# Local attention with score tiles of a strip's own seven rows, and seven value products a head on GpSimd

**Profile.** One profiled execution on the slowest core, in us unless ns is written; L12 is line 12 of the kernel. 1 busy time (PEld: TensorE's weight loads), 2 busy tenths in 40 slices (PEclk: granted clock), 3 DMA queues, 4 the chain that ended last, 5 costly groups with the idle time before them and its releaser, 6 DMA issues.

```text
span 1797.0 us, 60281 instructions
## 1 busy us (share of the span) xinstructions
PE 1435.7 (80%) x25001; PEld 704.2 (39%) x25001; DVE 1434.3 (80%) x1975; ACT 1051.5 (59%) x1883; POOL 1187.3 (66%) x860
## 2 busy tenths in 40 slices
PE   4999999999999999936887869777786876867745
PEld 2656666666666666610222212212221221213322
DVE  4776777777777777769999998999989899995924
ACT  3446777777777777735555747466574656543300
POOL 5334555555555555500999899999999999995700
PEclk9568999999999999956898998999999899997868
DMA  8702010202015101060225133252312422026079
GB/s 334 278 11 55 18 54 18 54 18 54 18 49 87 54 18 54 18 165 7 56 51 128 29 75 78 50 129 51 88 49 59 115 51 67 22 68 247 21 289 390
DMA packets 106860, 156.12 MB, mean 87 GB/s; under 512 B 71362, under 2 KB 83650, under 8 KB 100034
## 3 DMA queue, kind: packets, MB, share of 16 engines
q1 hardware_dynamic: 106690, 153.60, 29.2%
HBM read 81.92 MB, written 65.20 MB: 82 GB/s over the span
## 4 chain that ended last, share of the span: by engine, by line
PE 39%; POOL 27%; DVE 16%; issue 12%; ACT 2%; SPq 1%; DMA 1%; DVEq 0%; POOLq 0%
POOL arena L800 20%; PE PS L1312 6%; PE PS L1471 5%; PE PS L1321 5%; PE PS L1337 5%; POOL arena L811 4%; DVE arena L1104 4%; PE PS L1289 4%; DVE arena L1100 4%; PE PS L1281 4%; PE PS L1494 3%; PE PS L1300 2%; PE PS L1351 2%; DVE arena L1211 2%; PE PS L1419 2%
## 5 line engine op out<-in xcount | busy, mean ns | idle before, releaser
L800 POOL TENSOR_TENSOR arena<-arena 128x2016 f32<-128x2016 f32 (+2 forms) x168 | 604.9, 3635 | 78.9 <-PE PS L1419 78.7
L1211 DVE TENSOR_TENSOR arena<-arena,PS 128x1568 f32<-128x1568 f32 x348 | 610.3, 1778 | 39.6 <-PE PS L1471 32.6
L766 POOL TENSOR_TENSOR arena<-arena,consts 128x196 f32<-128x196 f32 x512 | 294.3, 608 | 278.1 <-ACT arena L850 278.1
L1471 PE MATMUL PS<-arena,consts 32*32 32x392 f32 x12800 | 391.3, 513 | 83.8 <-DVE arena L1211 46.9
L992 ACT ACTIVATE PS<-arena 128x392 f32<-128x392 f32 x348 | 172.9, 499 | 271.4 <-DVE arena L1211 269.5
L1419 PE MATMUL PS<-arena,consts 128*32 128x504 f32 (+2 forms) x1664 | 225.6, 618 | 119.9 <-POOL arena L800 76.7
L1471 PEld LDWEIGHTS PS<-arena,consts 32*32 32x32 f32 x12800 | 140.2, 104 | 337.4 <-DVE arena L1211 179.1
L1100 DVE TENSOR_REDUCE arena<-PS 128x8 f32<-128x392 f32 x256 | 143.3, 560 | 142.3 <-PE PS L1312 140.9
L875 ACT ACTIVATE arena<-PS 128x512 f32<-128x512 f32 x256 | 153.0, 598 | 155.0 <-PE PS L1321 151.6
L811 POOL TENSOR_TENSOR arena<-arena 128x1568 f32<-128x1568 f32 x52 | 159.3, 3076 | 49.0 <-ACT arena L938 21.6
L1321 PE MATMUL PS<-consts,arena 128*128 128x128 f32 x1024 | 176.6, 297 | 0.2
(11 more groups left out here) (105 smaller groups left out, 1670.6 us busy)
## 6 DMA issues: line engine op xcount, KB each, us to landing
arena<-x_wide_dram SPq DMA_DIRECT2D x256, 82.5 KB, 2.1
arena<-x_wide_dram SPq DMA_DIRECT2D x32, 660.0 KB, 8.3
x_wide_dram<-arena SPq DMA_DIRECT2D x12, 1125.0 KB
arena<-in_x_dram SPq DMA_DIRECT2D x8, 1568.0 KB, 15.2
x_wide_dram<-arena SPq DMA_DIRECT2D x64, 196.0 KB, 4.4
x_dram<-arena SPq DMA_DIRECT2D x8, 1568.0 KB, 7.4
attn_dram<-arena SPq DMA_DIRECT2D x256, 49.0 KB, 2.9
arena<-x_dram SPq DMA_DIRECT2D x8, 1568.0 KB, 18.9
```

Of the source, the lines that this page charges most:

```text
L766: i = nc.gpsimd.tensor_tensor(k_bd[k][:, r], keys.unsqueeze(1).to_broadcast([P, HEADS_T, S]), head_mask.unsqueeze(2).to_broadcast([P, HEAD ...
L800: nc.gpsimd.tensor_tensor(tile, x_part, by, ALU.mult).then_inc(pool_tile, 1)
L1211: nc.vector.tensor_tensor(by_channel(v_tiles[n % V_RING]), shifted_values(half, k), over_channels(PS[:, 2 + n % W_BANKS, 0:PIX]), ALU.mult ...
L1471: mm = nc.tensor.matmul(PS[dst, 4 + i, 0:PIX], ident[src, src], tile[src, c * PIX:(c + 1) * PIX], start=done == 0, stop=done == NK - 1)
```

**Starting point.**

- median of 3 runs: 1789.05 us (1788.67 to 1808.39)
- profiled execution, its own time: 1798.7 us
- its span: 1797.0 us
- mean granted TensorE clock: 0.92
- TensorE matmul busy: 1435.7 us (80%)
- VectorE busy: 1434.3 us (80%)
- ScalarE busy: 1051.5 us (59%)
- GpSimd busy: 1187.3 us (66%)
- `L1211` VectorE value products: 348, 1778 ns each
- `L800` GpSimd score products: 168, 3635 ns each
- `L811` GpSimd value products: 52, 3076 ns each

**Task.**

```python
patches = extract_patches(x)                      # the 25 shifts of x, zeros outside
p = patches.reshape(N, NHEADS, hdim, K2, H, W)
q = x.reshape(N, NHEADS, hdim, 1, H, W)
scores = (p * q).sum(axis=2, keepdims=True)
att = softmax(scores, axis=3)
out = (p * att).sum(axis=3).reshape(N, D, H, W)
out = jnp.einsum('ndhw,od->nohw', out, w_out) + b_out[None, :, None, None]
x = x + out                                       # x of the attention was _gn(x)
```

**Modification.**

- Every score tile covers the strip's own 7 rows, 1568 columns. Of the rows above a strip, whose scores were made twice (by the strip that owns them and by the one below), nothing is made any more: TensorE adds the last dy rows of the strip above with a second, shifted sum matrix `fold_below`, four short matmuls more for each tile with dy > 0.
- The pixels for the scores are loaded with 9 rows a strip in place of 11, and have 5 scaling pieces in place of 6.
- Both rings have 4 buffers in place of 3.
- GpSimd makes 7 value products a head in place of 5 (the last head's shares stay), VectorE 43 in place of 45.
- The running maximum starts as a copy that ScalarE makes of the first map; before, VectorE's first maximum read two maps.
- Some constants share room with others; the scheduler's estimates follow.

```diff
...
 HALO = HR * WP
-RAW = HR * W
+SR = GR + R
+BELOW = SR * WP
 PIX = GR * W
...
 CH = HD // 2
-TILE = CH * (GR + R) * W
 HALF_PLANE = [(dy, dx) for dy in (2, 1) for dx in range(-2, 3)] + [(0, 2), (0, 1)]
...
 GROUP = P // GROUPS
+TILE = GROUPS * PIX
 STORES = 16 * GROUPS * CH
-CONSTS, ROOM = 2300, 50904
+CONSTS, ROOM = 2053, 51151
 ROW = W + 2 * R
...
 MAX_STEPS = len(MAX_MAPS) - 1
-MAX_FROM = 22
+MAX_FROM = 20
 QUADS = 5
-S_RING, V_RING = 3, 3
+S_RING, V_RING = 4, 4
 W_BANKS = 2
-RECIPROCAL_AT = 24
+RECIPROCAL_AT = 25
 SCALE_AT = [1, 3]
-SHARE_AT = [[9, 13], [18, 21, 24]]
-POOL_SHARE = [[(16, 18), (17, 21, 22)]] * (LH - 1) + [[range(18, NK), range(15, NK)]]
+SHARE_AT = [[8, 11, 14], [17, 19, 21, 23]]
+POOL_SHARE = [[(13, 16, 18), (13, 17, 21, 22)]] * (LH - 1) + [[range(18, NK), range(15, NK)]]
 LATE = (LH - 1, 1)
...
-def shape_of(t):
-
-    return GR + HALF_PLANE[t][0], W
+def pieces_of(kind):
+
+    return GROUPS + 1 if kind == "s" else CH + 2
...
-    SUM_LAG = 0.6
+    SUM_LAG = 1.0
     TOTAL = 0.8
...
         if kind == "score":
-            rows, cols = shape_of(step[2])
-            columns = GROUPS * rows * cols
-            after = [freed, ("pixels", "s", j, step[3], GROUPS + 1)]
+            columns = TILE
+            after = [freed, ("pixels", "s", j, step[3], pieces_of("s") - 1)]
             if n < 2 * S_TILES:
...
     for j in range(LH):
+        add("act", ("seed", j), 0.5, [("copy", j, MAX_MAPS[0][0]), ("reciprocal", j - 1) if j else None])
         for m in range(MAX_STEPS):
-            add("dve", ("max", j, m), TIMES["max"], [("copy", j, MAX_MAPS[m + 1][0]), ("reciprocal", j - 1) if j and not m else None])
+            add("dve", ("max", j, m), TIMES["max"], [("copy", j, MAX_MAPS[m + 1][0]), None if m else ("seed", j)])
         for m in range(SUB_PARTS):
...
         for t in range(S_TILES):
-            rows, cols = shape_of(t)
             before = ("copy", j, t - 1) if t else ("copy", j - 1, S_TILES - 1) if j else None
...
                 n = RING_AT[("score", j, t, a)]
-                add("pe", ("sum", ("score", j, t, a)), 0.2 + 1.67e-3 * rows * cols,
+                add("pe", ("sum", ("score", j, t, a)), 0.85 + (0.1 + 0.095 * t_dy(t) if t_dy(t) else 0),
                     [("score", j, t, a), before, ("sum", RING_ORDER[n - 1]) if n else None], SUM_LAG if j else 0.1)
...
             free = [s for s in V_ORDER + RING_ORDER if s[:3] == ("value", j - 1, a)]
-        for piece in range(GROUPS + 2):
-            add("act", ("pixels", kind, j, a, piece), 0.9 if piece < GROUPS else 0.7,
+        for piece in range(pieces_of(kind)):
+            add("act", ("pixels", kind, j, a, piece), 0.7 if piece >= GROUPS else 0.9 if kind == "v" else 0.77,
                 free + [("pixels", kind, j, a, piece - 1) if piece else None],
...
-        xs_halves = [room(GROUPS * HALO).rearrange("p (g h w) -> p g h w", g=GROUPS, h=HR) for _ in range(4)]
+        xs_halves = [room(GROUPS * BELOW).rearrange("p (g h w) -> p g h w", g=GROUPS, h=SR) for _ in range(4)]
         sc = [room(NK * PIX).rearrange("p (k n) -> p k n", k=NK)]
+        room(-used[1] % HW)
         early_pairs = used[1] // HW
...
             dy, dx = HALF_PLANE[t]
-            r0, rows = R - dy, GR + dy
             X = xs_halves[s_buf(j, a)]
-            tile = ring[RING_AT[step] % S_RING][:, 0:GROUPS * rows * W]
-            here, there = X[:, :, r0:r0 + rows, R:R + W], X[:, :, R:R + rows, R + dx:R + dx + W]
+            tile = ring[RING_AT[step] % S_RING]
+            here, there = X[:, :, 0:GR, R:R + W], X[:, :, dy:dy + GR, R + dx:R + dx + W]
             if dx == -1:
                 here, there = there, here
-            return tile.rearrange("p (g h w) -> p g h w", g=GROUPS, h=rows), here, there
+            return tile.rearrange("p (g h w) -> p g h w", g=GROUPS, h=GR), here, there
...
                 for c in range(CH):
-                    off = (g // 2 * C + j * HD + a * CH + c) * LINE + BP // 2 * (g % 2) * H * ROW
+                    off = (g // 2 * C + j * HD + a * CH + c) * LINE + (R + BP // 2 * (g % 2) * H) * ROW
                     at = x1_flat[0:1, off:off + 1]
-                    src = bass.AP(at.tensor, at.offset, [[STRIP, GROUP], [1, HALO]])
+                    src = bass.AP(at.tensor, at.offset, [[STRIP, GROUP], [1, BELOW]])
                     dst = xs_halves[n][c * GROUP:(c + 1) * GROUP, g].rearrange("p h w -> p (h w)")
...
                     return
-                end = piece - GROUPS
-                if end == 0:
+                end = piece - GROUPS if kind == "v" else 1
+                if piece == GROUPS:
                     act.wait_ge(pixels_scaled, PIXEL_ORDER.index((kind, j, a)) + 1)
-                h = (0, R + GR)[end]
+                h = GR if kind == "s" else (0, R + GR)[end]
                 rows = X[:, :, h:h + R, R:R + W]
...
+            def seed_max(j):
+                act.wait_ge(sc_copied, j * S_TILES + MAX_MAPS[0][0] + 1)
+                if j:
+                    act.wait_ge(lden_done, j)
+                nc.scalar.activation(smax, sc[j % 2][:, MAX_MAPS[0][1], :], ACT.Copy).then_inc(lmax_seeded, 1)
+
             def exponentials_of_part(j, m):
...
                     square(step)
+                elif step[0] == "seed":
+                    seed_max(step[1])
                 elif step[0] == "exp":
...
                     nc.vector.tensor_copy(par_s[c * GROUP:(c + 1) * GROUP, :, :, g], src[:, :, :, c])
+            nc.vector.memset(no_rows, 0.0)
             nc.vector.tensor_copy(row_par, PS[:, 2, 0:2 * C]).then_inc(row_par_ready, 1)
-            nc.vector.tensor_reduce(fold, ident.rearrange("p (c r) -> p r c", c=GROUPS), AX_X, ALU.add)
+            step(nc.vector.tensor_reduce(fold, ident.rearrange("p (c r) -> p r c", c=GROUPS), AX_X, ALU.add))
+            step(nc.vector.tensor_copy(fold_below[:, 1:GROUP], fold[:, 0:GROUP - 1]))
+            step(nc.vector.memset(fold_below[:, 0:GROUP:RG], 0.0))
             for late in range(2):
...
                     dve.wait_ge(lmax_done, MAX_STEPS * j + m)
-                elif j:
-                    dve.wait_ge(lden_done, j)
-                so_far = smax if m else sc[j % 2][:, MAX_MAPS[0][1], :]
-                nc.vector.tensor_tensor(smax, sc[j % 2][:, slot, :], so_far, ALU.max).then_inc(lmax_done, 1)
+                else:
+                    dve.wait_ge(lmax_seeded, j + 1)
+                nc.vector.tensor_tensor(smax, sc[j % 2][:, slot, :], smax, ALU.max).then_inc(lmax_done, 1)
...
                 await_ring_tile(pe, task)
-                rows, cols = shape_of(t)
+                above = HALF_PLANE[t][0] * W
                 tile = ring[RING_AT[task] % S_RING]
                 for g in range(GROUPS):
-                    mm = nc.tensor.matmul(PS[g * GROUP:(g + 1) * GROUP, 0, 0:rows * cols], fold,
-                                          tile[:, g * rows * cols:(g + 1) * rows * cols], start=a == 0, stop=a == 1)
+                    mm = nc.tensor.matmul(PS[g * GROUP:(g + 1) * GROUP, 0, above:above + PIX], fold,
+                                          tile[:, g * PIX:(g + 1) * PIX], start=a == 0, stop=a == 1 and not above)
+                if above:
+                    for g in range(GROUPS):
+                        mm = nc.tensor.matmul(PS[g * GROUP:(g + 1) * GROUP, 0, 0:above], fold_below,
+                                              tile[:, (g + 1) * PIX - above:(g + 1) * PIX], start=False, stop=a == 1)
                 mm.then_inc(ring_summed, 1)
...
```

More of the change, by code:

```diff
@@ L354, in build @@
         pair_T = const(P)
-        row_par = const(2 * C)
-        no_rows = const(R * W)
+        row_par, no_rows = w_T_all[:, 0:2 * C], w_T_all[:, 2 * C:2 * C + R * W]
         t_scale, t_bias, t_tmp = const(BP), const(BP), const(BP)
         fold = w_nat_all[:, PIX:PIX + GROUP]
+        fold_below = w_nat_all[:, PIX + GROUP:PIX + 2 * GROUP]
         par_s = chunk_stats[:, 0:2 * 2 * LH * GROUPS].rearrange("p (n q g) -> p n q g", n=2, g=GROUPS)
@@ L431, in build @@
         row_par_ready = sem("row_par_ready")
-        no_rows_ready = sem("no_rows_ready")
         edges_stored = sem("edges_stored")
@@ L447, in build @@
         sc_copied = sem("sc_copied")
+        lmax_seeded = sem("lmax_seeded")
         lmax_done = sem("lmax_done")
@@ L712, in _ @@
             nc.gpsimd.memset(edge_ones, 1.0)
-            nc.gpsimd.memset(no_rows, 0.0).then_inc(no_rows_ready, 1)
             nc.gpsimd.memset(slot_mask, 1.0).then_inc(masks_ready, 1)
```

**After the run.** Run time went down by 3.0%.

The changed kernel takes 1743.91 us (median of 4 runs, 1737.05 to 1752.45), the kernel before 1796.56 us beside it (4 runs). The ratio is 0.9704, with a 95% interval from 0.9624 to 0.9784: 3% faster. In a second comparison it was 1743.51 us and 0.9711 (0.9644 to 0.9778). A median here takes in every run of its kernel, while a ratio leaves out the slow runs, those more than 1.5% above the fastest of their kernel, of which there was one with the seven products on the long tiles and one of the kernel before.

A forecast was written before the change was run, and what follows sets the result against it. The prediction took VectorE to bound the local attention's beat: 4.4 us less work and 1.5 less waiting, seven beats 7 x 5.9 = 41 us, plus 4 in head 0. Sum: 1789 - 45 = 1744 us, range 1726 to 1767.

The forecast's parts named there:

- GpSimd's share: GpSimd, per head: shorter score tiles save 13.4 us, two more value products of 3.04 us add 6.1, net -7.3 us.
- VectorE thus sets the beat: Local attention: VectorE, losing 4.4 us against GpSimd's 7.3, paces each beat (107.0 us between two reciprocals).
- The first maximum: VectorE, per head: the maximum from two SBUF operands, 1.36 us, should become one like the others at about 0.56.
- The fourth buffers: Both rings: a fourth buffer should take a third of VectorE's 4.5 us of waiting per beat, -1.5 us.
- Head 0: Head 0's scores, made on VectorE: 7.5 us less, of which 4 counted, since that stretch also waits for scaled pixels.
- TensorE as the way to a slower kernel: TensorE's added matmuls, if 0.5 us a tile, delay VectorE: about 1824 us; slower by over 2% given chance 0.04.

**Why the prediction was right, and where a step of it was not.**

The prediction was 1744 us (1726 to 1767), and 1743.91 us was measured: the direction is right, and so is the size within the range. That the two times agree to 0.1 us is luck. The forecast was 45 us off 1789 us; beside the changed kernel the kernel before took 1796.56 us, so the measured difference is 52.7 us. And the sum isn't right term by term.

**Main cause.** The score products on GpSimd got shorter. Ten tiles of 2016 and ten of 1792 columns a head became 1568, and GpSimd's score products took 75.0 us a head in place of 87.2. With the short tiles, but three buffers and five products on GpSimd as before, the kernel took 1760.8 us, a ratio of 0.9859 to the kernel before, which is 25 us of the gain. (That kernel also has ScalarE's start of the maximum, which saves VectorE 0.8 us a head, and the lighter loads.) In the profiled executions 22.9 us of it lie between the first and the last subtraction of the maximum, seven heads apart, and 18.5 of these are time in which VectorE had stood idle (32.9 us before, 14.4 us then). It comes by way of TensorE, whose order is fixed: its waits for score products fell from 62.0 to 16.8 us between 900 and 1500 us, and VectorE, whose value products stand behind those sums, waited 5.9 us in place of 23.4.

When small products that cost 13.4 us a head were added to GpSimd in that kernel, and nothing else, with every engine's order as it was, it took 1811.7 us, a ratio of 1.0118 in place of 0.9859. The gain hangs on GpSimd's time, then. How much of it, that run doesn't say: it overshoots, with GpSimd busy as long as in the kernel before and the seven heads 29 us longer. The scheduler had also given TensorE another order for the short tiles, and what that order is worth by itself wasn't measured. Shorter sums on TensorE are no rival, since its score sums took more time with the short tiles (169.4 us in place of 144.7 between 900 and 1500 us).

The moved products need the short tiles: the same seven products a head on GpSimd with the long tiles made the kernel before slower, 1819.8 us, ratio 1.0191.

**GpSimd's share, right.** 13.4 us a head less were forecast, by columns, and 12.2 were measured; two more value products of 3.06 us were priced at 6.1.

**"VectorE thus sets the beat", the step that failed.** The prediction gave each beat only what VectorE's own work lost: 3.4 us for two products by the starts of the instructions (3.6 as the prediction counted) and 0.8 for the first maximum. By it the short tiles alone would have brought 5.6 us in seven beats and 4 in head 0, about 10 us; they brought 25. And the two moved products would have brought 7 x 3.6 = 25 us; with four buffers they brought 2 to 5 us by the medians (1746.0 and 1748.9 us without them, 1743.9 and 1743.5 with them) and 9 by the trace. The first error is 15 us too little and the second about 16 to 23 us too much; that they cancel is why the total came out near, and it is luck too. What failed is the rule behind it, that of two full engines the fuller sets the pace, which puts what the two cost each other through TensorE at nothing: VectorE lost its waits as soon as GpSimd had room, and got them back (3.3 to 21.0 us in 600) as soon as its own work became shorter.

**The first maximum, right.** 1364 ns a head before, now 563 like the others. "GPSIMD Engine Reference" of the Trainium skill, section "Specifications", says that GpSimd and VectorE share SBUF interfaces and contend where VectorE's instruction has two SBUF inputs. The trace agrees: the first maximum of head 0 had two such inputs as well, and took 0.57 us at 809.78 us, when GpSimd was idle; those of heads 1 to 7, beside a busy GpSimd, took 1.36 us.

**The fourth buffers, about right in size.** A third of VectorE's waiting was forecast, 1.5 us a beat or 10.5 us. With three buffers in place of four the changed kernel took 1755.0 us, 11 us more (17 by the ratios); without the moved products the fourth buffers brought 15 us (1760.8 to 1746.0). The moved products brought about the same with three buffers (1760.8 to 1755.0 us) as with four (1748.9 to 1743.5), 5 to 6 us each time, so the two parts don't depend on each other as far as the medians show.

**Head 0, a little low.** 4 us were counted, 6.2 us were measured from its first score product to its first subtraction (69.2 to 63.0 us).

**TensorE as the way to a slower kernel, real and small.** The prediction put up to 0.5 us a tile on it, which would have made the kernel slower. Without the additional matmuls the kernel took 1733.2 us beside 1743.5, 10 us for 160 tiles: 0.06 us for each (a likely size, since the 95% intervals of the two ratios overlap a little). They cost part of the gain and not all of it.

**What to carry to other kernels.**

Two engines that share no data are coupled all the same when a third one works through both their results in a fixed order. The work that one of them loses is then not the gain: ask how long the third engine stands waiting for each, and whose results lie behind that wait. And where two engines are both over 95% busy, make room on the one that is to take the work before moving it there; moved first, it made this kernel 1.9% slower.

**What was not expected of the hardware.**

- GpSimd's score products run at two speeds. In the kernel before, 2016 columns with operands dy rows apart took 4009 ns and 1792 took 3588 ns, 1.99 and 2.00 ns a column. With GpSimd's columns put back and both operands from the same row they took 3584 and 3191 ns, 1.78 a column in both. In the kernel before the products with dy = 0, whose operands begin in one row too, took 2816 ns for 1568 columns, 1.80 a column. So the distance of the operands in rows is a likely cause; it wasn't isolated, and the run that put the columns back also made the operands of the tiles with dx = 0 identical.
- VectorE's score products, also with two SBUF inputs, are slower beside a busy GpSimd too. In the kernel before, two of 1568 columns took 3.49 us with GpSimd idle, and the last two of head 0, of the same size, 7.06 us; GpSimd began its own at 849.6 us:

```profile
844.72 3.49 DVE L1184 TENSOR_TENSOR arena<-arena 128x1568 f32<-128x1568 f32 x2
...
849.27 7.06 DVE L1184 TENSOR_TENSOR arena<-arena 128x1568 f32<-128x1568 f32 x2
```

- The first block, the same in all the kernels, ended at quite different times: head 0's first score product began between 772.7 and 800.7 us in the profiled executions. So stages are compared by distances within them, and the medians of four runs are no sharper than some microseconds.
